# Low parts of queries and keys taken by VectorE, keys centred by a bias, and fewer unread matmuls in an audio tower kernel

**Profile.** The page is one execution under the profiler, slowest core; times in us unless marked ns, Lnnn a source line. Parts: engine busy times, 40 slices in busy tenths (PEclk is TensorE's granted clock), DMA queues, the critical chain, the costliest instruction groups (busy, mean ns, idle before and its releaser), DMA issues.

```text
span 299.9 us, 4211 instructions; the slowest of 8 cores (294.2 to 299.9 us)
## 1 busy us (share of the span) xinstructions
PE 270.0 (90%) x1456; PEld 183.0 (61%) x1456; DVE 169.4 (56%) x500; ACT 161.5 (54%) x349; POOL 28.0 (9%) x55
## 2 busy tenths in 40 slices
PE   7699999884299997899999899999999999999992
PEld 4354454542154442453464458888879989998991
DVE  1255454787995789858473744674736622541321
ACT  2642334344029585569579585857546565554550
POOL 7050010100000010210011201120100000000000
PEclk9955557795579999989999999999999999999998
DMA  4558900000000000000000004000130050003200
GB/s 106 130 148 293 262 9 0 0 4 0 0 0 0 2 0 2 0 0 3 0 0 2 1 0 88 19 0 2 9 108 3 2 105 13 0 2 35 82 2 13
DMA packets 9819, 10.84 MB, mean 36 GB/s; under 512 B 2068, under 2 KB 6408, under 8 KB 9800
## 3 DMA queue, kind: packets, MB, share of 16 engines
q1 hardware_dynamic: 9800, 10.59, 14.0%
HBM read 10.18 MB, written 0.41 MB: 35 GB/s over the span
## 4 chain that ended last, share of the span: by engine, by line
PE 76%; DVE 11%; ACT 10%; issue 2%; POOL 0%; ACTq 0%; POOLq 0%
PE ps L710 14%; PE ps L724 14%; PE ps L429 6%; PE ps L498 5%; ACT ex L809 4%; PE ps L559 4%; PE ps L609 4%; PE ps L613 4%; PE ps L542 3%; DVE maxes L1009 3%; PE ps L476 3%; PE ps L630 3%; DVE choose_work L1025 2%; DVE top_v L1021 2%; PE ps L451 2%
## 5 line engine op out<-in xcount | busy, mean ns | idle before, releaser
L1009 DVE TENSOR_REDUCE maxes<-ps 125x2 f32<-125x750 f32 x48 | 43.7, 936 | 32.4 <-PE ps L498 32.3
L913 ACT ACTIVATE moe_hidden<-ps,mb 128x188 f32<-128x188 f32 x128 | 45.6, 414 | 27.3 <-PE ps L710 27.0
L710 PE MATMUL ps<-h2nT,mw 128*128 128x188 f32 x256 | 51.5, 325 | 0.0
L724 PE MATMUL ps<-moe_hidden,mw 128*128 128x188 f32 x256 | 50.6, 323 | 0.0
L724 PEld LDWEIGHTS ps<-moe_hidden,mw 128*128 128x128 f32 x256 | 42.2, 190 | 1.3
L809 ACT ACTIVATE ex<-ps 125x750 f32<-125x750 f32 x48 | 36.2, 795 | 12.1 <-PE ps L542 11.5
L710 PEld LDWEIGHTS ps<-h2nT,mw 128*128 128x128 f32 x256 | 41.9, 190 | 0.5 <-issue 0.2
L429 PE MATMUL ps<-ones_f 128*128 128x376 f32 x38 | 22.7, 719 | 11.6 <-DVE choose_work L1025 9.4
L959 POOL TENSOR_TENSOR rstd<-veps,mhalf 94x2 f32<-94x2 f32 (+1 forms) x20 | 15.1, 756 | 183.4 <-DVE veps L1052 183.4
L1218 DVE TENSOR_TENSOR gated<-ps,gate_bc 128x188 f32<-128x188 f32 x28 | 9.9, 353 | 26.9 <-PE ps L724 26.8
L559 PE MATMUL ps<-ex,v 125*32 125x375 f32 x192 | 20.2, 494 | 0.0
(11 more groups left out here) (179 smaller groups left out, 394.7 us busy)
## 6 DMA issues: line engine op xcount, KB each, us to landing
mw<-in_W SPq DMA_DIRECT2D x1, 2048.0 KB
gate_bc<-gate_scratch SPq DMA_DIRECT2D x4, 376.0 KB, 6.0
gate_bc<-gate_scratch SPq DMA_DIRECT2D x4, 282.0 KB, 5.5
x<-in_x SPq DMA_DIRECT2D x4, 187.5 KB
w<-in_ffn_w SPq DMA_DIRECT2D x2, 256.0 KB, 4.8
mask_rows_loaded<-in_consts SPq DMA_DIRECT2D x1, 384.0 KB, 6.1
gate_bc<-gate_scratch SPq DMA_DIRECT2D x4, 94.0 KB, 4.7
out<-h SPq DMA_DIRECT2D x4, 94.0 KB
```

Of the source, the lines that this page charges most:

```text
L710: last = mm(ps[:, ring_bank(done), NB * k:NB * k + NB], mw1[:, e, 128 * f:128 * f + 128], h2nT[b][:], start=True, stop=True)
L724: last = mm(ps[:, output_bank(b, e), 0:NB], mw2[:, e, f, :], mh[e % 2][:, f, :], start=(f == 0), stop=(f == NF - 1))
L913: fn(mh[e % 2][:, f, :], ps[:, ring_bank(2 * done + half), NB * k:NB * k + NB], ACT.Relu, bias=mb1[:, NF * e + f:NF * e + f + 1]).then_inc ...
L1009: vv.tensor_reduce(maxes[0:TP, t, b, 2 * p:2 * p + 2], ps[0:TP, bank:bank + 2, 0:N], AX.X, ALU.max).then_inc(A["maxed"], 1)
```

**Timings so far.**

- measured, median of 3 runs: 303.25 us (302.34 to 303.5)
- profiled execution, slowest core (core 1): span 299.9 us
- the eight cores' spans: 294.2 us (core 6) to 299.9 us
- PE / DVE / ACT busy in the span: 90% / 56% / 54%
- chain that ended last, by engine: PE 76%, DVE 11%, ACT 10%, issue 2%
- of it the unread matmuls, L429: 6%
- granted TensorE clock, 40 slices of 7.5 us, in tenths: `9955557795579999989999999999999999999998`

**Computes.**

```python
def _forward(x, qkv_w, ...):                    # x: 32 x 375 x 128, float32
    scale = 1.0 / np.sqrt(dk)                   # 8 heads, dk = 16
    qkv = (x @ qkv_w + qkv_b).reshape(B, N, 3, H, dk)
    q, k, v = (jnp.moveaxis(qkv, (2, 3), (0, 2))[i] for i in range(3))
    scores = jnp.einsum('bhnd,bhmd->bhnm', q, k) * scale
    M = jnp.max(scores, axis=-1) - jnp.mean(scores, axis=-1)
    _, top_idx = jax.lax.top_k(M, 93)           # a quarter of the rows of each head
    row_sel = ...                               # True at top_idx
    attn = jax.nn.softmax(jnp.where(row_sel[..., None], scores, -1e9), axis=-1)
    x = _layernorm(x + (attn @ v) @ out_w + out_b)
    # then: FFN 128-512-128 with GELU, layernorm, convolution of 3, max pooling
    # (375 rows to 188), ELU, layernorm
h = _forward(x, ...)
h = h + distance_attention(_layernorm(h))
h = h + mixture_of_experts(_layernorm(h))       # 8 experts of 512, the best 2 weighed
```

**Modification.** VectorE now forms both low parts from the projection's bank in one operation each (bank plus bias less high part), so the eight matmuls with the negated identity and ScalarE's eight copies of their results go. Keys are projected from the uncentred input; a one-column matmul of the key weights with the input's sum gives the keys' mean, which ScalarE scales and adds as a bias when it writes the high part (and VectorE for the low part). The centred copy of the input is gone. The nine unread matmuls among the scores go, and four instead of six run at the start; the four in the choice stay. VectorE's order gets the remainders (`a`) between the reductions; on PE and ACT `a` has two steps fewer.

```diff
-WARM = 6
+WARM = 4
+KSUM = 400
 WARM_ROUNDS = 4
-WARM_UNITS = (2, 6, 10)
...
 "PE":
-    "a0 a0 a0 a0 a0 a0 s0 s0 a0 s0 a0 s0 s0 a1 s0 s0 a1 a1 s0 a1 s0 a1 s0 a1 s0 s0 s1 a1 s1 s1 s1 a2 s1 a1 s1 s1 a2 "
+    "a0 a0 a0 a0 s0 s0 a0 s0 a0 s0 s0 a1 s0 s0 a1 a1 s0 s0 s0 a1 s0 s0 s1 a1 s1 s1 s1 a2 s1 a1 s1 s1 a2 a2 s1 s1 "
...
 "DVE":
-    "s0 s0 s0 s0 s0 s0 k0 m0 s0 s0 s0 s0 s0 s0 s1 s1 k1 s1 s1 k0 s1 k2 s1 m0 s1 s1 s1 s1 s1 s1 s2 m0 s2 s2 s2 s2 s2 "
+    "a0 a0 s0 s0 s0 s0 s0 s0 k0 m0 s0 a1 s0 a1 s0 s0 s0 s0 s1 s1 k1 s1 s1 k0 s1 k2 s1 m0 s1 a2 s1 a2 s1 s1 s1 s1 "
+    "s2 m0 s2 s2 s2 s2 s2 s2 s2 s2 a3 k1 s2 a3 k0 s2 s2 s3 k0 c0 c0 c0 c0 c0 k1 c0 c0 c0 k3 k2 c0 c0 k3 c0 c0 c0 "
...
 TensorE, project(b)
                 mm(ps[:, 5, 0:NE], wqkv[:, 0:C], xT[u][:], start=True, stop=True).then_inc(A["q_proj"], 1)
+                mm(ps[:, 4, KSUM:KSUM + 1], wqkv[:, C:2 * C], xsum[:, b:b + 1], start=True, stop=True).then_inc(A["k_mean"], 1)
                 yield
...
-                pe.wait_ge(A["xcT"], b + 1)
-                mm(ps[:, 6, 0:NE], wqkv[:, C:2 * C], xcT[u][:], start=True, stop=True).then_inc(A["k_proj"], 1)
-                yield
-                if b == 0:
-                    pe.wait_ge(s_minus, 1)
-                for n, bank in (("q", 5), ("k", 6)):
-                    pe.wait_ge(A[n + "_hi"], b + 1)
-                    mm(ps[:, bank, 0:NE], minus_id[:], parts[n][0][:], start=False, stop=True,
-                       skip_group_check=True).then_inc(A[n + "_rem"], 1)
-                    yield
+                mm(ps[:, 6, 0:NE], wqkv[:, C:2 * C], xT[u][:], start=True, stop=True).then_inc(A["k_proj"], 1)
+                yield
...
 TensorE, scores(b)
-                    if b < CHOICES[0][1] and unit in WARM_UNITS:
-                        keep_warm(score_banks(n))
...
 ScalarE, project(b)
                 fn(xT[u][:, 0:N], ps[:, 4, 0:N], ACT.Identity, accum_out=xsum[:, b:b + 1]).then_inc(A["xT"], 1)
-                act.wait_ge(A["xT"], b + 1)
-                fn(xneg[:, b:b + 1], xsum[:, b:b + 1], ACT.Copy, scale=-1.0 / N).then_inc(A["xneg"], 1)
-                act.wait_ge(A["xneg"], b + 1)
-                fn(xcT[u][:, 0:N], ps[:, 4, 0:N], ACT.Identity, bias=xneg[:, b:b + 1]).then_inc(A["xcT"], 1)
                 yield
...
+                act.wait_ge(A["k_mean"], b + 1)
+                fn(kneg[:, b:b + 1], ps[:, 4, KSUM:KSUM + 1], ACT.Copy, scale=-1.0 / N).then_inc(A["kneg"], 1)
+                act.wait_ge(A["kneg"], b + 1)
                 act.wait_ge(A["k_proj"], b + 1)
-                fn(parts["k"][0][:], ps[:, 6, 0:NE], ACT.Copy).then_inc(A["k_hi"], 1)
-                yield
-                act.wait_ge(A["q_rem"], b + 1)
-                fn(parts["q"][1][:], ps[:, 5, 0:NE], ACT.Identity, bias=bqT).then_inc(A["q_lo"], 1)
-                yield
-                act.wait_ge(A["k_rem"], b + 1)
-                fn(parts["k"][1][:], ps[:, 6, 0:NE], ACT.Copy).then_inc(A["k_lo"], 1)
+                fn(parts["k"][0][:], ps[:, 6, 0:NE], ACT.Identity, bias=kneg[:, b:b + 1]).then_inc(A["k_hi"], 1)
                 yield
...
 VectorE
+            def remainders(b):
+                if b == 0:
+                    dve.wait_ge(s_w0, 16)
+                for n, bank, bias in (("q", 5, bqT), ("k", 6, kneg[:, b:b + 1])):
+                    dve.wait_ge(A[n + "_hi"], b + 1)
+                    vv.scalar_tensor_tensor(parts[n][1][:], ps[:, bank, 0:NE], bias, parts[n][0][:].bitcast(F32),
+                                            ALU.add, ALU.subtract).then_inc(A[n + "_lo"], 1)
+                    yield
```

More of the change, by code:

```diff
@@ L68 @@
     "SP":
[19 rows of a table removed]
-    "ACT":
[11 rows of a table removed]
-    "POOL":
[6 rows of a table removed]
-    "DVE":
[12 rows of a table removed]
[19 rows of a table added]
+    "ACT":
[11 rows of a table added]
+    "POOL":
[6 rows of a table added]
+    "DVE":
[13 rows of a table added]
 }
@@ L181, in audio_tower @@
         bqT = early[:, P_BQ:P_BQ + 1]
-        minus_id = sb("minus_id", [128, 128], F32R)
         sel_f, kc_sel = passing([("stacking_loaded", [128, S_END]), ("mask_rows_loaded", [2 * MH, K_SEL])], F32)
@@ L217, in audio_tower @@
         xT = [sb(f"xT{u}", [128, NE]) for u in range(2)]
-        xcT = [sb(f"xcT{u}", [128, NE]) for u in range(2)]
         xsum = sb("xsum", [128, B])
-        xneg = sb("xneg", [128, B])
+        kneg = sb("kneg", [128, B])
         parts = {n: [sb(f"{n}_part{u}", [128, NE], F32R) for u in range(2)] for n in "qk"}
@@ L305, in audio_tower @@
         s_msel = sem("s_mask_rows_rounded")
-        s_minus = sem("s_minus_identity")
         s_e = sem("s_euler")
@@ L313, in audio_tower @@
         A = {n: sem("A_" + n) for n in
-             "x_turned xT xneg xcT q_proj k_proj v_proj q_hi k_hi v q_rem k_rem q_lo k_lo pair stack scores maxed".split()}
+             "x_turned xT k_mean kneg q_proj k_proj v_proj q_hi k_hi v q_lo k_lo pair stack scores maxed".split()}
         T = {n: sem("T_" + n) for n in "turned rows chain mask".split()}
@@ L445, in project @@
                 if b == 0:
-                    pe.wait_ge(s_end, 4)
+                    pe.wait_ge(s_end, 2)
                     pe.wait_ge(s_w0, 16)
@@ L937, in _ @@
                 g_.memset(xT[u][:, N:NE], 0.0).then_inc(s_end, 1)
-                g_.memset(xcT[u][:, N:NE], 0.0).then_inc(s_end, 1)
             for b in range(B):
@@ L995, in single @@
                 dve.wait_ge(T["chain"], cnt[0])
-            dve.wait_ge(s_id, 16)
-            vv.tensor_scalar(minus_id[:], ident, -1.0, None, ALU.mult).then_inc(s_minus, 1)
             dve.wait_ge(s_stk, 16)
@@ L1233, in experts @@
                 yield
-            run_in_order("DVE", {"s": scores, "c": choose, "f": attention, "k": rest, "g": route, "m": experts})
+            run_in_order("DVE", {"a": remainders, "s": scores, "c": choose, "f": attention, "k": rest, "g": route, "m": experts})
 def kernel(**inputs):
```

**After the run.** Faster: a run takes 1.4% less time than it did.

The changed kernel took 298.89 us (median, 298.41 to 299.73) against 303.38 us for the kernel before in the same comparison: ratio 0.9856, 95% interval 0.9832 to 0.9879. It is faster by 4.5 us, inside the range, about half of the 8.5 us that were forecast. Timed again on another occasion, beside two of the experiments, it took 299.38 us, ratio 0.9888 (0.9849 to 0.9927). Executions whose two dies ran at different clocks are left out of every ratio.

What follows compares the result with a forecast made beforehand. TensorE was taken to bound the kernel ahead of the first choice. At most 15.2 us leave (11.8, 1.6, 1.8), less about 5; of some 10 us, 8.5 reach the end, giving 294.7 us, range 288.5 to 300.5 us.

Steps and rivals of the forecast that it cites:

- the 8.5 us that were forecast: Whole kernel: the gain taken from a choice some 10 us earlier, within 6.6 to 10 us.
- What bounds the stage: Ahead of the first choice: TensorE at half clock bounds the kernel, busy 14.28 of 15 us; the choice releases the rest.
- The nine calls among the scores: Among the scores ahead of the choice: removing nine unread matmuls takes 11.8 us, 21.1% of 56 us, off the chain.
- The two first calls: At the start: four of twelve unread matmul records go, 1.8 us, taken as 1.6 us because the identity lands at 5.00 us.
- The negated identity: Ahead of the first choice: its matmuls leave TensorE's chain, 3.2%, 1.8 us.
- six remainders ahead of the choice: On VectorE ahead of the choice: some 0.55 us each, with room beside reductions of 34 us of 56.
- What was taken back: Ahead of the choice: about 5 us lost again as reductions and copies become the wait and full clock may return later.
- the 10 us that the choice was to begin earlier: At the first choice: it should begin some 10 us earlier, at 60 to 61 us instead of 70.6.
- The pass to the end: From the choice to the end: 0.66 to 1 of the 10 us arrives, 6.6 to 10 us.
- The way in which it could have become slower: Scores and first 20 us of attention: clock stays at half, costing some 15 us, about 311 us; chance of slower 0.08.

**Why the prediction was right, and where its sum was not.**

**The main cause.** The kernel became 4.5 us faster (303.38 to 298.89 us) because unread matmuls left TensorE's program ahead of the first choice of rows. With only the nine calls among the scores taken out of the kernel before it took 300.79 us (ratio 0.9888, interval 0.9845 to 0.993); with two of the six first calls out as well 301.04 and, timed again, 300.33 us (ratio 0.9888, 0.9859 to 0.9918), which is the ratio of the whole change on the same chip (0.9888, 0.9849 to 0.9927). Beside that, low parts by VectorE and centring by a bias together added nothing that could be measured.

**What bounds the stage.** The prediction put the bound on TensorE at half clock ahead of the choice, with the choice releasing the rest. That held: the slowest core's choice began 3.5 us earlier (70.6 to 67.1 us) and its span fell by 3.6 us (299.9 to 296.3).

**The nine calls among the scores.** They were sized at 11.8 us of chain, 21% of the 56 us ahead of the choice. As work that is their length: with all of them put into the changed kernel it took 312.88 us, without them 301.69 us, 11.2 us less. In the kernel before, removal was worth only 2.9 us, because there the clock came back while they ran: from 45 to 60 us its eight cores had 0.66 to 1.00, without the nine calls 0.50 to 0.61.

**The two first calls.** Sized at 1.6 us. Alone they were worth nothing (ratio 0.9996, 0.9957 to 1.0034), nor were they once the nine calls were out of the kernel before (300.79 us with them, 301.04 and 300.33 us without). In the changed kernel putting them back cost 2.8 us against its first timing (301.69 against 298.89 us) and 2.3 us against its second. On the slowest core of the changed kernel the transposes ended near 6 us, but the query projection then waited 1.4 us for its weights until 7.47 us; with six first calls it began at 8.45 us on the slowest core, 1.0 us later. So the start explains a part of the loss at most; the slowest core with six first calls also ran at 0.55 and 0.59 of the clock from 100 to 120 us. How the loss divides between the start and this lower clock stays open.

**The negated identity and the bias.** The prediction sized the negated identity, which TensorE no longer applies, at 1.8 us and gave the bias no price. Together they came to nothing: with the nine calls out and six first calls the kernel took 300.79 us without this arithmetic and 301.69 us with it, and on core 0 of each the identity's 2.4 us of chain had become 1.7 us of waits for reductions and 0.7 us of the one-column matmul, with the choice at 67.2 and 67.3 us. That hides two effects of opposite sign. With only the unread calls taken away the kernel took 300.33 us; with the bias as well 302.16 us (0.9963, 0.9936 to 0.999); with VectorE's low parts in place of the negated identity on top, and the order of steps that goes with them, 299.38 us (0.9888, 0.9849 to 0.9927). So the low parts were worth more than they were sized at, 2.8 us, and the bias cost 1.8 us. How the bias costs more than its 0.7 us of matmul was not settled. With all unread calls kept, the same arithmetic made the kernel before 9.2 us slower (312.88 against 303.65 us, ratio 1.0275, 1.0223 to 1.0328), as cores then stayed near half clock: 0.50 to 0.61 from 45 to 60 us on the five slow cores of one execution, where the eight of the kernel before had 0.66 to 1.00.

The prediction gave VectorE six remainders ahead of the choice at 0.55 us each. There were eight, as the fourth batch's are made before the choice too, at 0.60 us each: 4.8 us instead of 3.3. The Trainium skill (VectorE: DVE Perf Modes, section "The TRN2 errata — SBUF-src ops pay a fixed extra latency per instruction") gives VectorE 120 cycles plus one per column from a bank to SBUF, at 0.96 GHz; for 376 columns that is an estimate of 0.52 us. The trace has 0.60 for these operations, which also read an operand from SBUF, and the measurement decides.

**What was taken back: the step that missed.** From the time of the matmuls that leave, the prediction took back about 5 us for waits that surface and a clock that returns later. It was about twice that. Between 15 us and the choice the chains of the slowest cores, 55.6 us before and 52.2 us after, show it:

| part of the chain | before, us | after, us |
|---|---|---|
| unread matmuls | 21.3%, 11.8 | 0 |
| negated identity | 3.2%, 1.8 | 0 |
| one-column matmul for the keys' mean | 0 | 1.3%, 0.7 |
| waits for reductions | 11.8%, 6.6 | 21.4%, 11.2 |
| other matmuls (scores, stacking, projections, values, transposes) | 60.2%, 33.5 | 72.7%, 37.9 |

13.6 us left, and 9.7 us came back: 0.7 by the new matmul, 4.6 by waits for reductions, 4.4 by the other matmuls; ScalarE's part of the chain grew by 0.4 us. The other matmuls are the same ones in both kernels and took longer: all their records in this stretch, on the chain or not, were 157 with 42.2 us of busy time before and 156 with 48.4 us after. The clock, 0.77 from 45 to 60 us and 0.80 from 60 to 75 us before, was 0.50 in both after, TensorE's lower level of 1.2 GHz. The waits came with the fewer unread calls: with the nine alone taken away they are 21.2% of the chain too, so the unread calls had been covering time in which VectorE caught up. So of the 10 us that the choice was to begin earlier, 3.5 came, and the time stayed inside the range near its upper end (298.89 us, end at 300.5 us).

**The pass to the end.** The share of an earlier choice that reaches the end was taken as 0.66 to 1; it was 1 between the slowest cores. Between cores and kernels it varies, because the clock can fall once more behind the choice: with only the unread calls taken away the slowest core began its choice at 64.0 us, 3.1 us before the changed kernel's, and still ended 1.9 us later (298.2 against 296.3 us), at 0.50 from 100 to 110 us.

**The way in which it could have become slower.** The prediction named a clock that stays at half through the scores and for the first 20 us of attention, at about 311 us. The first half of it came on the slowest core, at 0.50 from 15 us up to the choice. The second did not: the changed kernel's slowest core ran at 0.91 from 90 to 110 us. That left the gain positive.

**What to carry to other kernels.**

Unread matmuls that are to hold a clock are paid for by every core and repaid only where the clock does return, and the time is that of the slowest core: judge them by the clock and the span of all cores, not of one. When filler leaves an engine's program, count first what stood hidden beside it (here 4.6 us of waits for reductions) before its length is called a gain. And parts of a change that add up to nothing may each be worth something: here the bias cost 1.8 us and the low parts on VectorE gave 2.8 us back, which only a kernel with one of the two could show.

**What the hardware did that I had not expected.**

TensorE can be busy nearly all the time and not get its clock back. With all unread calls put back into the changed kernel, core 0 was busy 14.28 of 15 us from 30 to 45 us and stayed at 0.50, while core 1, with the same instructions and its first transposes 0.5 us later (7.62 against 7.12 us), had 1.00 at 12.11 us busy. The two began their first choice at 77.7 and 60.0 us and ended at 308.4 and 287.8 us. A small edit dealt this anew: with the keys centred by the bias and nothing else changed, the cores of one execution of the kernel before lay between 296.4 and 313.4 us. The Trainium skill (TensorE: Matmul & The Clock Gate, section "What's actually happening") says that the array runs at half rate by default and that activity releases it. These traces agree in part only. In the kernel before, core 1 was busy 5.13 of 7.5 us from 7.5 to 15 us, at 0.96, and had 0.50 from 15 to 30 us; core 6 was busy less, 4.64 of 7.5 us, and had 0.86 from 15 to 30 us. And from 35 to 47 us core 1 was busy all 12.00 us and stayed at 0.50. What decides the return was not settled.
